# Reordering a block's batches through DRAM, with one expert run over all of them first

## The chip, the cores and the metric

The kernel runs on one core of a Trainium2 chip, as one program and one launch. The metric is device time in microseconds (us), the median of several runs. The engines named below are PE (TensorE), DVE (VectorE), ACT (ScalarE), POOL (GpSimd) and SP (SyncE, which here only issues DMAs); each works through its own queue in order and waits for the others by semaphores.

## The reference

x has 32 batches of 64 tokens with 1024 features, in float32.

```python
x = x + attention(per_batch_mix(x))          # 16 heads, causal, rotary; Wq, Wk, Wv, Wo
h = per_batch_adapter(x)                     # one 1024 x 1024 matrix of 16 for each batch
gate_scores = softmax([h, ratio of mean |h| over two parts of the tokens] @ gate_w + gate_b)
top_val, top_idx = top_k(gate_scores, 2)     # of 3 experts; top_val normalised to sum 1
for i in range(2):
    j = top_idx[:, 0, i]                     # the experts that token 0 of a batch picks
    moe += top_val[..., i:i+1] * expert_out[j, batch]
x = x + moe
# expert e: act_e(h @ w1[e] + b1[e]) @ w2[e] + b2[e]; act: tanh, gelu, silu for e = 0, 1, 2
```

So each batch uses two of the three experts in full, and excludes one. Which ones is known only when the router has run. The reference's own drawn inputs give, for the four blocks of eight batches that the kernel works in (batches of a block numbered 0 to 7):

| block | excludes expert 0 | excludes 1 | excludes 2 | users of 0, 1, 2 | first to last user of 0, 1, 2 |
|---|---|---|---|---|---|
| 0 | 5, 6 | 0 to 4 | 7 | 6, 3, 7 | 0-7, 5-7, 0-6 |
| 1 | 1, 2, 3, 5, 7 | 0, 4, 6 | none | 3, 5, 8 | 0-6, 1-7, 0-7 |
| 2 | 2, 5 | 0, 1, 3, 4, 6, 7 | none | 6, 2, 8 | 0-7, 2-5, 0-7 |
| 3 | 0, 5 | 1, 2, 3, 4, 7 | 6 | 6, 3, 7 | 1-7, 0-6, 0-7 |

## The kernel before

Activations lie with features on the 128 partitions and tokens along the free dimension: `xT` (the residual), `yy` (the adapter's output h, split into a high and a low part), `ha_hi`/`ha_lo` (an expert's hidden layer). A block is 512 tokens. Every float32 product is made of three matmuls of split operands (`three`, L533: high x high, high x low, low x high). A weight **piece** is 128 output features: 128 x 1024 values, 512 KB. SP loads it into one of four slots of `raw` (`fill`, L328: it waits until the piece four places earlier has been split), ACT and DVE split it (`split`, L874; `lo_piece`, L1136), and PE runs its 8 chunks x 3 matmuls (`gemm`, L565).

A block goes through attention in eight slabs. Into the slabs of block i + 1 the adapter pieces of block i are woven (`WOVEN`), one batch of `yy` being finished in each of the first slabs; the last block has no slab to share and does six batches of adapter pieces in a row. Then come the experts (`experts`: PE L762, ACT L991, DVE L1366): for each expert 8 pieces of w1, whose results ACT passes through the activation into `act_t` and DVE multiplies with the batch's coefficients (`scale`, L1371), and 8 pieces of w2, whose results DVE adds to `xT` (`share`, L1387). The pieces of the three experts are numbered f = 0 to 47. The router (`router`, DVE L1218) runs beside the first pieces of expert 0.

Expert e does not run over all 512 tokens. The router's last steps write `spans`: first batch and size of the shortest stretch that holds all users of e, at least `SPAN0` = 4. `for_span` (L306) loads both into registers and branches to one of five bodies, for sizes 8 to 4 in this order in the program, in which matmuls take `size * 64` columns at an offset from a register. Non-users inside the stretch have coefficient zero. Only the first product of expert 0 runs over all eight batches, since the router is not done by then. With the table above the sizes are 8, 4, 7 in block 0, then 7, 7, 8, then 8, 4, 8, then 7, 7, 8.

After a w2 piece of the last expert, POOL's queue stores that part of `xT` (L516, 256 KB in rows of 2 KB); when half of them are stored it loads the next block's `xT` (L522). The output projection of the next block (`project`, PE L670, DVE L1346) adds to that `xT`.

Of the kernel before, what the change touches and what calls it, by code (L numbers as in the profile page):

```python
# [42 lines left out]
NE = 3  # L43
# [50 lines left out]

C_ID, C_TWO, C_SEL, C_MASK, C_ROT, C_ONE, C_EIGHT, C_FROM, C_TO = 0, 128, 192, 320, 448, 512, 516, 520, 528
C_END = C_TO + BB

def shape_constants():  # L100
# [18 lines left out]
    c[:, C_FROM:C_FROM + BB] = BB - np.arange(BB)  # L119
    c[:, C_TO:C_TO + BB] = 1 + np.arange(BB)  # L120
# [33 lines left out]
def build(nc, x_pairs, x_cols, ids_mix, ids_adapter, mix_w, wq, wk, wv, wo, adapter_w, gate_w,  # L154
          gate_last, gate_b, w1, b1, w2, b2, consts, out):
    ctx = ExitStack()
    with ctx:
# [57 lines left out]
        spans = sb("spans", [1, 2, NE], I32)  # L215
# [22 lines left out]
        picked, used, first_in, last_in = small(2, 2, NE * NP), small(NE, NP, 2), small(NE, BB), small(NE, BB)  # L238
        s_from, s_to, s_sum, s_size, s_end = (small(NE) for _ in range(5))
# [49 lines left out]
        spans_ready = sem("spans_ready")  # L289
# [37 lines left out]
        def _(sp):  # L327
            def fill(pos, s, src):  # L328

                sp.wait_ge(w_hi, pos + 1)  # L330
                sp.wait_ge(w_lo, pos + 1)
                sp.dma_start(raw[:, s, :], src).then_inc(raw_ready[s], 16)
# [53 lines left out]
            def fill_wo(pos0, js, blk):  # L386

                ids = [sp.value_load(ida[0:1, bass.ds(blk * BB + b, 1)], min_val=0, max_val=15)
                       for b in range(FIRST)]
                for j in js:  # L390
                    b, c = WO[j]
                    fill(pos0 + j, j % RING, wo[c, :, :] if b == "o" else adapter_w[ids[b] * NC + c, :, :])

            sp.wait_ge(const_landed, 16 * N_CONST)
            fill_wo(POS_O0, range(6), 0)
# [4 lines left out]
            fill_wo(POS_O0, range(6, NWO), 0)  # L400

            def iteration(i, last):
                if not last:
                    mixw = sp.snap(i + 2)
                k = Counts(sp, i, last)
                if not last:
# [9 lines left out]
                if last:  # L416
                    firsts = [adapters(b) for b in range(FIRST, BB)]
                    for off in range(NWOVEN * NC):
                        fill(k.pos + off, off % RING, adapter_w[firsts[off // NC] + off % NC, :, :])
                else:  # L420
# [12 lines left out]
                for e in range(NE):  # L433
                    for j, w in enumerate((w1, w2)):
                        with sp.Fori(0, NC // RING) as g:
                            for s in range(RING):
                                fill(k.pos + (g * RING + (k.f0 + (e * 2 + j) * NC + s)), s,
                                     w[g * RING + (e * NC + s), :, :])
                if not last:
# [6 lines left out]
                    fill_wo(k.pos + POS_O, range(NWO), i + 1)  # L446
# [7 lines left out]
        def _(pool):  # L454
# [43 lines left out]
            def iteration(i, last):  # L498
# [10 lines left out]
                for n in range(NC):  # L509

                    use = k.fuse[n % 2] + NF // 2 - NC // 2 + n // 2
                    done = k.use[n % 2] + (use + 2)
                    if not last:
                        done = pool.snap(done)
                    pool.wait_ge(drained[n % 2], done)
                    pool.dma_start(out[i, :, n, :], xT[:, n, :]).then_inc(out_stored[n // HC], 16)  # L516
                    if not last and n in (HC, NC - 1):

                        h = int(n == NC - 1)
                        c = slice(h * HC, h * HC + HC)  # L520
                        pool.wait_ge(out_stored[h], i * (16 * HC) + 16 * HC)
                        pool.dma_start(xT[:, c, :], x_cols[i + 1, :, c, :]).then_inc(xT_landed[h], 16)  # L522
# [4 lines left out]
            for h in range(2):  # L527
                pool.wait_ge(out_stored[h], 16 * HC * NBLK)
# [3 lines left out]
        def _(pe):  # L532
# [229 lines left out]
            def experts(k):  # L762
# [52 lines left out]
                for e in range(NE):  # L815
                    for p in range(NP):
                        mm = pe.matmul(banks[:, CB[e], p * P:p * P + P], coef_w[:, e, p, :],
                                       ident, start=True, stop=True)
                mm.then_inc(coef_spread, 1)
                chunks(3 % RING, GB[1], "yy", range(HC, NC)).then_inc(gemm_done, 1)  # L820
                pe.wait_ge(spans_ready, k.i + 1)
                for f in range(4, NC):
                    expert_piece(k, f, 0)
                for e in range(NE):
                    def pieces(first, n):
                        for j in range(int(e == 0), 2):
                            with pe.Fori(0, NC // RING) as g:
                                for s in range(RING):
                                    expert_piece(k, (e * 2 + j) * NC + s, g,
                                                 (act_hi, act_lo, k.act + e * NC) if s == 0 and j == 1 else None,  # L830
                                                 (first, n))

                    for_span(pe, k, e, pieces)
# [36 lines left out]
        def _(act):  # L870
# [120 lines left out]
            def experts(k):  # L991
# [4 lines left out]
                def activate(e, f, g, func):  # L996
                    act.wait_ge(gemm_done, k.pos + (g * RING + (k.f0 + f + 1)))
                    act.activation(act_t[:, f % 2, :], banks[:, GB[f % 2], :], func,  # L998
                                   bias=b1_t[:, e, bass.ds(g * RING + f % NC, 1)])\
# [15 lines left out]
                activate(0, 0, 0, ACT.Tanh)  # L1015
# [3 lines left out]
                activate(0, 1, 0, ACT.Tanh)  # L1019
# [6 lines left out]
                activate(0, 2, 0, ACT.Tanh)  # L1026
                scaled_hi(0, 1, 0)
                scaled_hi(0, 2, 0)
                for m in range(3, NC):
                    split_ahead(m)  # L1030
                    activate(0, m, 0, ACT.Tanh)
                    scaled_hi(0, m, 0)
                for e, func in enumerate((ACT.Tanh, ACT.Gelu, ACT.Silu)):
                    if e > 0:
                        with act.Fori(0, NC // RING) as g:
                            for s in range(RING):
                                split_ahead(e * 2 * NC + s, g)
                                activate(e, e * 2 * NC + s, g, func)
# [92 lines left out]
        def _(dve):  # L1131
# [86 lines left out]
            def router(k):  # L1218
# [76 lines left out]
                for edge, col in ((first_in, C_FROM), (last_in, C_TO)):  # L1295
# [271 lines left out]
```

## Time and profile before

| | us |
|---|---|
| median of 3 runs (lowest, highest) | 2394.57 (2393.28, 2398.83) |
| the profiled execution: device time | 2405.0 |
| its span, first to last instruction | 2403.4 |
| PE busy / DVE / ACT / POOL | 2242.6 / 1447.9 / 1048.5 / 402.7 |
| DMA queue of SP: moved, share of 16 engines' time | 311.26 MB, 39.2% |

The profile's clock is the TensorE clock that was granted (1.00 is the upper of its two levels, 2.4 GHz; the mean of this execution is 0.964). A stage is best cut at the last addition to `xT` of each expert, since that instruction ends the expert's last piece.

### The profile page before, as it was taken

How to read it: one execution, taken by the hardware profiler on the slowest of the kernel's cores; microseconds unless marked ns; L12 is line 12 of the kernel's file. 1: busy time of each engine (PE TensorE's matmuls, PEld its weight loads, DVE VectorE, ACT ScalarE, POOL GpSimd, SP SyncE). 2: the span in 40 equal slices, each digit the busy share in tenths (PEclk: the TensorE clock that was granted, in tenths of full speed). 3: DMA queues.
4: the chain of work that ended last, by engine and by line, in shares of the span. 5: the costliest groups of instructions: out<-in, count | busy, mean ns of one | idle time of the engine just before them, and what ended most of it. 6: DMA issues, size and time to landing. Idle time of an engine off the chain costs nothing.

```text
span 2403.4 us, 35606 instructions
## 1 busy us (share of the span) xinstructions
PE 2242.6 (93%) x11394; PEld 1888.8 (79%) x11394; DVE 1447.9 (60%) x1737; ACT 1048.5 (44%) x1378; POOL 402.7 (17%) x243
## 2 busy tenths in 40 slices
PE   9998999999789999999989999999996999789998
PEld 7776887778689787787888878778786877568987
DVE  5665778865355648876544464887654446755433
ACT  3333655533333445553343244555334425743431
POOL 3451133330000023441000002344100000000000
PEclk9999999999889979999999997999998999999999
DMA  4223555522235535542322553554233356833322
GB/s 156 70 70 126 200 190 174 175 75 97 74 122 202 182 129 193 184 141 70 115 86 86 192 189 119 193 185 140 70 106 95 117 167 221 291 128 115 97 88 71
DMA packets 91439, 330.67 MB, mean 138 GB/s; under 512 B 13284, under 2 KB 13284, under 8 KB 89188
## 3 DMA queue, kind: packets, MB, share of 16 engines
q1 hardware_dynamic: 87524, 311.26, 39.2%
q0 software_dynamic: 3712, 16.78, 1.9%
q8 instruction: 118, 1.93, 0.4%
q14 instruction: 85, 0.70, 0.1%
HBM read 319.61 MB, written 8.39 MB: 136 GB/s over the span
## 4 chain that ended last, share of the span: by engine, by line
PE 62%; DVE 12%; issue 10%; ACT 6%; POOL 5%; DMA 3%; DVEq 0%; ACTq 0%; SPq 0%; POOLq 0%
PE banks L534 19%; PE banks L536 18%; PE banks L535 18%; DVE w_lo_t L1134 5%; POOL scratch L478 3%; DMA raw<-in_adapter_w 3%; ACT w_hi_t L872 2%; PE banks L642 2%; PE banks L643 2%; DVE row_max L1186 1%; DVE scratch L1182 1%; PE banks L660 1%; POOL scratch L480 1%; DVE row_sum L1190 1%; PE banks L774 1%
## 5 line engine op out<-in xcount | busy, mean ns | idle before, releaser
L1134 DVE TENSOR_TENSOR w_lo_t<-raw,w_hi_t 128x1024 fp32r<-128x1024 f32 x576 | 743.6, 1312 | 91.6 <-ACT w_hi_t L872 67.5
L872 ACT ACTIVATE w_hi_t<-raw 128x1024 fp32r<-128x1024 f32 x576 | 593.1, 1054 | 362.1 <-PE banks L536 312.0
L534 PE MATMUL banks<-ha_hi,w_hi_t 128*128 128x512 f32 (+1 forms) x1536 | 588.2, 383 | 11.4 <-DVE xT L1398 5.5
L535 PE MATMUL banks<-ha_lo,w_hi_t 128*128 128x512 f32 (+1 forms) x1536 | 580.5, 378 | 0.0
L536 PE MATMUL banks<-ha_hi,w_lo_t 128*128 128x512 f32 (+1 forms) x1536 | 580.3, 378 | 0.0
L534 PEld LDWEIGHTS banks<-ha_hi,w_hi_t 128*128 128x128 f32 x1536 | 292.4, 190 | 67.2 <-issue 12.6
L534 PE MATMUL banks<-yy,w_hi_t 128*128 128x512 f32 (+1 forms) x768 | 290.7, 379 | 54.5 <-issue 49.5
L536 PEld LDWEIGHTS banks<-ha_hi,w_lo_t 128*128 128x128 f32 x1536 | 292.3, 190 | 48.0
L535 PEld LDWEIGHTS banks<-ha_lo,w_hi_t 128*128 128x128 f32 x1536 | 292.6, 191 | 45.8
L535 PE MATMUL banks<-yy,w_hi_t 128*128 128x512 f32 (+1 forms) x768 | 287.5, 374 | 0.0
L536 PE MATMUL banks<-yy,w_lo_t 128*128 128x512 f32 (+1 forms) x768 | 286.9, 374 | 0.0
L642 PE MATMUL banks<-w_hi_t,yy 128*128 128x512 f32 x512 | 210.2, 411 | 27.5 <-DVE w_lo_t L1134 23.8
L1377 DVE TENSOR_TENSOR scratch<-scratch,banks 128x512 f32<-128x512 f32 x96 | 65.6, 687 | 279.6 <-ACT scratch L998 274.8
L516 POOL DMA_DIRECT2D out<-xT x32 | 17.4, 545 | 1169.1 <-DVE xT L1398 1169.1
L534 PEld LDWEIGHTS banks<-yy,w_hi_t 128*128 128x128 f32 x768 | 150.2, 196 | 78.6 <-issue 52.2
L643 PE MATMUL banks<-w_lo_t,yy 128*128 128x512 f32 x512 | 201.7, 394 | 0.0
L467 POOL TENSOR_TENSOR raw<-qk_land 128x512 f32<-128x512 f32 x64 | 109.1, 1705 | 469.8 <-DVE w_lo_t L1134 279.2
L536 PEld LDWEIGHTS banks<-yy,w_lo_t 128*128 128x128 f32 x768 | 149.8, 195 | 21.2
L535 PEld LDWEIGHTS banks<-yy,w_hi_t 128*128 128x128 f32 x768 | 150.3, 196 | 20.3
L1398 DVE TENSOR_TENSOR xT<-banks,xT (+2 forms) x96 | 59.5, 619 | 168.3 <-PE banks L536 163.1
L642 PEld LDWEIGHTS banks<-w_hi_t,yy 128*128 128x128 f32 x512 | 97.0, 190 | 67.1 <-issue 32.7
L468 POOL TENSOR_TENSOR raw<-qk_land 128x512 f32<-128x512 f32 x64 | 129.9, 2030 | 0.0
(137 smaller groups left out, 2750.4 us busy)
## 6 DMA issues: line engine op xcount, KB each, us to landing
raw<-in_adapter_w SPq DMA_DIRECT2D x256, 512.0 KB, 4.3
raw<-in_w SPq DMA_DIRECT2D x192, 512.0 KB, 3.4
qk_land<-in_wq SPq DMA_DIRECT2D x32, 512.0 KB, 5.5
qk_land<-in_wk SPq DMA_DIRECT2D x32, 512.0 KB, 6.0
raw<-in_wv SPq DMA_DIRECT2D x32, 512.0 KB, 4.5
raw<-in_wo SPq DMA_DIRECT2D x32, 512.0 KB, 4.5
scratch<-in_x_pairs SPq DMA_DIRECT2D x8, 1024.0 KB, 7.1
xT<-in_x_cols POOLq DMA_DIRECT2D x8, 1024.0 KB, 6.7
```

What stands on the lines that cost most here:

```text
L467: pool.tensor_tensor(r[:, :, :, 0, :], even, odd, ALU.add)
L468: pool.tensor_tensor(r[:, :, :, 1, :], even, odd, ALU.subtract).then_inc(raw_ready[s], 16)
L478: pool.tensor_tensor(pr, pr, wide(row_max[:, :], P), ALU.subtract).then_inc(sm_shift, 1)
L534: pe.matmul(dst, l_hi, r_hi, start=start, stop=False)
L535: pe.matmul(dst, l_hi, r_lo, start=False, stop=False)
L536: return pe.matmul(dst, l_lo, r_hi, start=False, stop=stop)
L642: pe.matmul(banks[:, pair[half], :], still, w_hi_t[:, s, w], start=(c == 0), stop=False)
L643: mm = pe.matmul(banks[:, pair[half], :], still, w_lo_t[:, s, w], start=False, stop=(c == NC - 1))
L872: return act.activation(dst, src, ACT.Copy)
L1134: return dve.tensor_tensor(dst, src, hi.bitcast(F32), ALU.subtract)
L1377: dve.tensor_tensor(scaled_t[:, f % 2, :], act_t[:, f % 2, :], banks[:, CB[e], :], ALU.mult).then_inc(act_scaled, 1)
L1398: dve.tensor_tensor(xT[:, m, w], banks[:, GB[f % 2], w], xT[:, m, w], ALU.add)\
```

## The change

Expert 2 runs first, over all eight batches and without a branch. Meanwhile the batches of the block are given new places: those that exclude expert 0 first, then those that exclude 2, then those that exclude 1. The users of expert 1 are then the first places and those of expert 0 the last ones, and `spans` holds their number (at least 4). `yy` is saved to DRAM batch by batch as it is made and read back in the new order when expert 2's first product is done; `xT` is saved piece by piece as expert 2's second product is added and read back in the new order before expert 0's second product. Coefficients of experts 0 and 1 are spread straight into the new order. The output is stored batch by batch from the new places, now by SP's queue.

```diff
+FFN_ORDER = (2, 0, 1)
 def build(...):
+        slots = sb("slots", [1, BB], I32)
+        y_dram = nc.dram_tensor("y_dram", [P, NC, BB, 2, T], F32, kind="Internal").ap()
+        x_dram = nc.dram_tensor("x_dram", [P, NC, BB, T], F32, kind="Internal").ap()
...
 # SP
+            def save_y(k, b):
+                sp.wait_ge(y_hi, k.batch + (b + 1))
+                sp.wait_ge(y_lo, k.batch + (b + 1))
+                sp.dma_start(y_dram[:, :, b, :, :], yy[:, :, b, :, :].bitcast(F32)).then_inc(y_saved, 16)
...
+                        if c == 5:                                   # last block, after adapter piece 5
+                            save_y(k, b - FIRST)
...
+                            if piece == 7 and m == 0:                # other blocks, in the slabs
+                                save_y(k, 0)
+                                save_y(k, 1)
+                            if piece == 6 and 2 <= m:
+                                save_y(k, m)
+                            if piece == "v" and m == NWOVEN:
+                                save_y(k, NWOVEN)
...
+                for f in range(2 * NC - 2):
+                    ffn_fill(f)
+                    if last and f == 4:
+                        save_y(k, BB - 2)
+                    if f == (9 if last else 4):
+                        save_y(k, BB - 1)
+                ffn_fill(2 * NC - 2, gate=lambda: sp.wait_ge(spans_ready, routed))
+                slot = [sp.value_load(slots[0:1, b:b + 1], min_val=0, max_val=BB - 1) for b in range(BB)]
+                def y_read():
+                    sp.wait_ge(y_saved, saved)
+                    sp.wait_ge(gemm_done, read)                      # pieces 0 to 7 are done
+                ffn_fill(2 * NC - 1, gate=y_read)
+                for b in range(BB):
+                    sp.dma_start(yy[:, :, bass.ds(slot[b], 1), :, :]..., y_dram[:, :, b, :, :]...).then_inc(y_sorted, 16)
+                for m in range(NC):
+                    ffn_fill(2 * NC + m)
+                    sp.wait_ge(drained[m % 2], done)                 # piece 8 + m is added to xT
+                    sp.dma_start(x_dram[:, m, :, :], xT[:, m, :]...).then_inc(x_saved, 16)
+                ffn_fill(3 * NC)
+                ffn_fill(3 * NC + 1, gate=lambda: sp.wait_ge(x_saved, saved))
+                for b in range(BB):
+                    sp.dma_start(xT[:, :, bass.ds(slot[b] * T, T)], x_dram[:, :, b, :]).then_inc(x_sorted, 16)
...
+                def store(first, n, h):
+                    for b in range(BB):
+                        sp.dma_start(out[i, :, first:first + n, b * T:b * T + T],
+                                     xT[:, first:first + n, bass.ds(slot[b] * T, T)]).then_inc(out_stored[h], 16)
...
+                    for h in range(2):                               # not the last block
+                        fill_wo(k.pos + POS_O, range(h * RING, h * RING + 3), ids)
+                        fill_wo(k.pos + POS_O, (h * RING + 3,), ids, half_shared)
+                        store(h * HC, HC, h)
+                    fill_wo(k.pos + POS_O, range(8, NWO), ids)
...
+                    for m in range(NC):                              # the last block
+                        sp.wait_ge(drained[m % 2], shared(k, 5 * NC + m))
+                        store(m, 1, m // HC)
 # POOL
-                    pool.dma_start(out[i, :, n, :], xT[:, n, :]).then_inc(out_stored[n // HC], 16)
...
 # PE, experts
-                for e in range(NE):
-                    for p in range(NP):
-                        mm = pe.matmul(banks[:, CB[e], p * P:p * P + P], coef_w[:, e, p, :], ident, ...)
+                e = FFN_ORDER[0]
+                for p in range(NP):
+                    mm = pe.matmul(banks[:, CB[e], p * P:p * P + P], coef_w[:, e, p, :], ident, ...)
...
+                expert_piece(k, NC - 3, 0)
+                for b in range(BB):
+                    slot = pe.value_load(slots[0:1, b:b + 1], min_val=0, max_val=BB - 1)
+                    for e in FFN_ORDER[1:]:
+                        mm = pe.matmul(banks[:, CB[e], bass.ds(slot * T, T)], coef_w[:, e, b // 2, :],
+                                       ident[:, half], start=True, stop=True)
+                mm.then_inc(coef_sorted, 1)
...
+                                    if x == 1 and j == 0 and s == 0:
+                                        pe.wait_ge(y_sorted, k.i * (16 * BB) + 16 * BB)
...
+                    if x == 0:
+                        pieces(0, BB)
+                        continue
+                    for_span(pe, k, FFN_ORDER[x], pieces)
 # ACT: activate() takes the function of FFN_ORDER[x]: silu, tanh, gelu
 # DVE, router: eleven steps as before, now for the number of users, a key for each batch and its place
 # DVE, share
+                    if e == 1 and f % RING == 0:
+                        dve.wait_ge(x_sorted, k.i * (16 * BB) + 16 * BB)
```

## Rows read from the trace of the kernel before

**Rows 1.** The page's busy time of each engine, share of the span, instructions.

```profile
PE 2242.6 (93%) x11394; PEld 1888.8 (79%) x11394; DVE 1447.9 (60%) x1737; ACT 1048.5 (44%) x1378; POOL 402.7 (17%) x243
```

**Rows 2.** The page's chain that ended last, share of the span by engine.

```profile
PE 62%; DVE 12%; issue 10%; ACT 6%; POOL 5%; DMA 3%; DVEq 0%; ACTq 0%; SPq 0%; POOLq 0%
```

**Rows 3.** Groups by line and shape, PE: matmuls with fewer than 512 columns.

```profile
L534 PE MATMUL banks<-ha_hi,w_hi_t 128*128 x448 | 157.0, 351 | 9.5 <-DVE xT L1398 5.5 <-DVE ha_lo L1134 3.7 <-issue 0.2
...
L534 PE MATMUL banks<-yy,w_hi_t 128*128 x320 | 113.3, 354 | 47.6 <-issue 42.6 <-ACT scratch L998 5.0
```

**Rows 4.** Busy time by stage: length, engines with instructions, PEclk, DMA share, GB/s.

```profile
580.30:623.90 43.60, 42.76 (x189) 35.08 (x187) 22.94 (x27) 11.10 (x11) 0.00 (x0) 1.00 0.33 110
623.90:697.30 73.40, 54.04 (x384) 53.07 (x384) 37.74 (x49) 31.08 (x37) 0.00 (x0) 0.84 0.35 109
697.30:782.20 84.90, 80.72 (x385) 74.29 (x386) 39.26 (x48) 30.75 (x36) 4.39 (x8) 0.96 0.49 165
1162.30:1201.40 39.10, 38.19 (x189) 35.05 (x187) 22.43 (x27) 11.17 (x12) 0.00 (x0) 1.00 0.37 122
1201.40:1290.30 88.90, 80.91 (x384) 74.42 (x384) 39.41 (x49) 31.91 (x37) 0.00 (x0) 0.94 0.29 96
1290.30:1383.20 92.90, 89.50 (x389) 73.92 (x390) 39.91 (x48) 30.52 (x36) 4.36 (x8) 0.98 0.44 146
1763.00:1806.60 43.60, 42.75 (x189) 35.08 (x187) 22.97 (x27) 11.11 (x11) 0.00 (x0) 1.00 0.34 110
1806.60:1879.00 72.40, 53.50 (x386) 52.00 (x387) 37.72 (x49) 31.02 (x37) 0.00 (x0) 0.86 0.36 110
1879.00:1966.70 87.70, 87.30 (x386) 71.96 (x385) 39.94 (x49) 30.76 (x36) 4.36 (x8) 1.00 0.43 135
2180.50:2219.60 39.10, 38.20 (x189) 35.06 (x187) 22.43 (x27) 11.17 (x12) 0.00 (x0) 1.00 0.38 122
2219.60:2305.30 85.70, 79.83 (x384) 73.52 (x384) 39.41 (x48) 31.88 (x37) 0.00 (x0) 0.96 0.31 99
2305.30:2396.50 91.20, 88.95 (x384) 73.14 (x384) 36.25 (x45) 26.57 (x32) 3.77 (x7) 0.98 0.22 72
```

**Rows 5.** The same view of three short stretches, same columns.

```profile
10.00:13.00 3.00, 3.00 (x8) 1.33 (x8) 3.00 (x2) 0.87 (x1) 2.69 (x2) 1.00 0.08 16
676.40:697.30 20.90, 20.09 (x144) 19.88 (x144) 16.01 (x22) 7.29 (x7) 0.00 (x0) 0.86 0.56 176
2040.00:2110.00 70.00, 53.69 (x236) 37.51 (x236) 49.87 (x43) 50.87 (x69) 0.00 (x0) 0.97 0.87 291
```

**Rows 6.** Lines 309 and 318 on PE's sequencer: loads and branches, ns min/median/max.

```profile
L309 PEldq TENSOR_LOAD <-spans x1: 492/492/492, 575.3 to 575.3; - x1
...
L318 PEldq COMPARE_BRANCH  x3: 3297/3694/4641, 619.1 to 629.6; - x3
...
L318 PEldq COMPARE_BRANCH  x3: 64/69/3947, 695.8 to 696.1; - x3
```

**Rows 7.** Timeline of PE: start, length, line, tile, [idle before, its end].

```profile
552.06 2.94 PE L817 MATMUL banks<-cst,scratch 128*128 128x128 f32 x24 [0.93 <-DVE scratch L1285]
...
635.07 0.57 PE L534 MATMUL banks<-yy,w_hi_t 128*128 x1 [12.02 <-issue]
...
700.82 0.74 PE L534 MATMUL banks<-yy,w_hi_t 128*128 x1 [4.26 <-issue]
```

**Rows 8.** Timeline of ACT, the last block's router, same columns.

```profile
2137.50 1.28 ACT L1017 ACT_TABLE_LOAD   x1
```

**Rows 9.** Timeline of SP's DMA issues at the program's start, same columns.

```profile
3.78 9.26 SPq L351 DMA_DIRECT2D qk_land<-in_mix_w  x8
...
14.46 0.43 SPq L366 DMA_DIRECT2D gw_last<-in_gate_last  x1
14.93 0.43 SPq L367 DMA_DIRECT2D gb<-in_gate_b  x1
```

**Rows 10.** Timeline of DVE and POOL at the program's end, same columns.

```profile
2395.77 0.69 DVE L1398 TENSOR_TENSOR xT<-banks,xT 128x512 f32<-128x512 f32 x1 [4.09 <-PE banks L536]
2396.76 0.54 POOL L516 DMA_DIRECT2D out<-xT  x1 [4.90 <-DVE xT L1398]
```

More of the change, by code:

```diff
@@ L327, in _, with held, fill @@
         def _(sp):
-            def fill(pos, s, src):
-                sp.wait_ge(w_hi, pos + 1)
-                sp.wait_ge(w_lo, pos + 1)
+            def held(value):
+                return value if isinstance(value, int) else sp.snap(sp.compute_val(value))
+            def fill(pos, s, src, gate=None):
+                split = held(pos + 1)
+                if gate is not None:
+                    gate()
+                sp.wait_ge(w_hi, split)
+                sp.wait_ge(w_lo, split)
                 sp.dma_start(raw[:, s, :], src).then_inc(raw_ready[s], 16)
@@ L384, in _, with first_ids, fill_wo @@
             fill((NC - 1) * SLAB0 + 2, 2, wv[NC - 1, :, :])
-            def fill_wo(pos0, js, blk):
-                ids = [sp.value_load(ida[0:1, bass.ds(blk * BB + b, 1)], min_val=0, max_val=15)
-                       for b in range(FIRST)]
+            def first_ids(blk):
+                return [sp.value_load(ida[0:1, bass.ds(blk * BB + b, 1)], min_val=0, max_val=15)
+                        for b in range(FIRST)]
+            def fill_wo(pos0, js, ids, gate=None):
                 for j in js:
                     b, c = WO[j]
-                    fill(pos0 + j, j % RING, wo[c, :, :] if b == "o" else adapter_w[ids[b] * NC + c, :, :])
+                    fill(pos0 + j, j % RING, wo[c, :, :] if b == "o" else adapter_w[ids[b] * NC + c, :, :], gate)
             sp.wait_ge(const_landed, 16 * N_CONST)
-            fill_wo(POS_O0, range(6), 0)
+            ids0 = first_ids(0)
+            fill_wo(POS_O0, range(6), ids0)
             sp.wait_ge(pt_done, 2 * NC)
@@ L399, in _, with shared @@
             load_x(1, 2)
[L400 removed]
+            fill_wo(POS_O0, range(6, NWO), ids0)
+            def save_y(k, b):
+                sp.wait_ge(y_hi, k.batch + (b + 1))
+                sp.wait_ge(y_lo, k.batch + (b + 1))
+                sp.dma_start(y_dram[:, :, b, :, :], yy[:, :, b, :, :].bitcast(F32)).then_inc(y_saved, 16)
+            def shared(k, f):
+                return held(k.use[f % 2] + (k.fuse[f % 2] + f // 2 + 2))
             def iteration(i, last):
@@ L405, in iteration @@
                 k = Counts(sp, i, last)
+                saved = sp.snap(i * (16 * BB) + 16 * BB) if not last else (i + 1) * 16 * BB
                 if not last:
@@ new lines, in iteration @@
+                for f in range(3 * NC + 2, 4 * NC):
+                    ffn_fill(f)
+                for x2j in (4, 5):
+                    with sp.Fori(0, NC // RING) as g:
+                        for f in range(RING):
+                            ffn_fill(x2j * NC + f, g)
+                def store(first, n, h):
+                    for b in range(BB):
+                        sp.dma_start(out[i, :, first:first + n, b * T:b * T + T],
+                                     xT[:, first:first + n, bass.ds(slot[b] * T, T)]).then_inc(out_stored[h], 16)
@@ L508, in iteration @@
                     zero_mix()
[L509 to L515, printed above, removed]
-                    pool.dma_start(out[i, :, n, :], xT[:, n, :]).then_inc(out_stored[n // HC], 16)
-                    if not last and n in (HC, NC - 1):
-                        h = int(n == NC - 1)
+                if not last:
+                    for h in range(2):
                         c = slice(h * HC, h * HC + HC)
-                        pool.wait_ge(out_stored[h], i * (16 * HC) + 16 * HC)
+                        pool.wait_ge(out_stored[h], i * (16 * BB) + 16 * BB)
                         pool.dma_start(xT[:, c, :], x_cols[i + 1, :, c, :]).then_inc(xT_landed[h], 16)
@@ L1030, in experts @@
                     split_ahead(m)
-                    activate(0, m, 0, ACT.Tanh)
+                    activate(0, m, 0)
                     scaled_hi(0, m, 0)
-                for e, func in enumerate((ACT.Tanh, ACT.Gelu, ACT.Silu)):
+                for e in range(NE):
                     if e > 0:
@@ L1307, in router @@
                 yield
+            dve.memset(spans[:, 0, 1:2], 0)
             dve.sem_inc(w_lo, RING)
```

112 lines of the change are left out of this document (68 added, 44 removed).

## The prediction

> **What bounds the kernel now.** I read the page first: PE is busy for 93% of the span [rows 1], and the chain that ended last lies on PE for 62% and on "issue", time that no shown wait explains, for 10% [rows 2]. So columns taken off PE come off the time unless something replaces them. Then I cut the expert stages at each expert's last addition to xT [rows 4]: three rows a block, the first only expert 0's second product, the others 16 pieces each. Dividing gives the price of a piece: 43.6/8 = 5.45 us at size 8, 39.1/8 = 4.89 at size 7, 20.9/7 = 2.99 at size 4 [rows 4, 5]. It falls almost in proportion to the columns, so at size 4 PE is still the limit, not the weights' load or split. For sizes 6 and 5, which no row has, I take 4.25 and 3.6 from the line through 4 and 7. The sizes in the table agree with the trace: a product has 64 matmuls of each of the three kinds, and the 448 and 320 short ones [rows 3] are 7 second and 5 first products, just those that the table has below 8.
>
> A stage is longer than its 16 pieces. Size 8 with no wait before it has 87.7 - 87.2 = 0.5 us over; size 7 after one idle stretch of 4.26 us has 84.9 - 78.2 = 6.7; size 4 after one of 12.02 us has 73.4 - 47.8 = 25.6 [rows 4, 7]. These stretches end by "issue". The sequencer shows why: a branch that jumps over bodies takes 3.3 to 4.6 us, one that falls through 0.07 [rows 6]. Block 0 goes from body 8 to body 4 by three far jumps and to body 7 by one. Expert 0's loads began at 575.3, some 5 us before its first matmul [rows 6]: the sequencer runs a piece ahead and hides one jump there. The remainder beyond the idle time, 2.4 us at size 7 and 13.6 at size 4, goes with a lower granted clock in those stages (0.84 at size 4, between the levels 1.2 and 2.4 GHz) [rows 4], and with the boundaries between loops, which a shorter piece hides less.
>
> **The change, term by term.** Counted in batches per product, the old sizes are 8+8+4+4+7+7 = 38, 45, 40 and 45, together 168; the new order 2, 0, 1 has 8, 6, 4 in blocks 0, 2 and 3 and 8, 4, 5 in block 1, so 36, 34, 36, 36 = 142. The 26 units are 15%.
>
> Stages, by size and jumps. Expert 2's second product: 43.6 in each block (size 8, no branch). Expert 0 at size 6: 16 x 4.25 = 68 plus 3.5 (one far jump, mostly hidden by the sequencer's lead, and small boundaries) = 71.5. Expert 1 at size 4 after it: three far jumps (out of body 6, two into body 4), so 47.8 + about 13 idle + 13.6 = 74; 72 in the last block. Block 1: size 4 after two jumps partly hidden 65, size 5 after one jump 16 x 3.6 + 4.3 + 8 = 70.
> - block 0: 43.6 + 71.5 + 74 = 189 against 201.9: -13
> - block 1: 43.6 + 65 + 70 = 179 against 220.9: -42
> - block 2: 189 against 203.7: -14
> - block 3: 43.6 + 71.5 + 72 = 187 against 216.0: -29
>
> That is **-98**. If the boundaries cost nothing more the bound is -120; if sizes 5 and 6 lose as much as size 4 (13.6 instead of about 3 and 8), -60.
>
> What is added, first the DMAs. From rows 5, loads in 4 KB rows use a share of 0.87 for 291 GB/s, so all engines would move 334; the mix weights, in 256-byte rows, use 0.08 for 16 GB/s, so 200. For 512-byte rows I take 263, between them. Per block, 4.2 MB of yy go out and come back in 512-byte rows (16 us each way), 2.1 MB of xT go out in 2 KB rows (about 6 us) and come back in 256-byte rows (10.5 us), and 2.1 MB of output go in 256-byte rows.
> - yy comes back on SP's queue behind fill 15, about 2.5 us after piece 7, and expert 0 needs it 41 us later. In those 43.6 us the engines have weights for 0.33 of the time (14 us), yy 16 and the saves of xT 6: 36 of 44. Behind the reads wait the fills from 16 on, each needed some 27 us or more later. The new waits on SP (spans, saves, drained sums) end before the fill behind them is due. Cost 0.
> - xT comes back from 2.5 us after piece 17, and DVE's first addition of expert 0 wants it some six or seven pieces later: 25 us at size 6, 18 at size 4. 0 in three blocks; +4 in block 1, where fills queue behind it.
> - Output: for the first half SP waits for piece 43, and POOL loads the next xT only behind the stores: 2.5 + 5 to 10 + 8 us, against 17.5 until the projection's first addition and 8 more until PE starves. +1 in each of three blocks.
> - yy saves in the slabs: 8 of 0.5 MB in each of three blocks, where shares are near 0.5. I take +3 in all; 0 if hidden, +45 if each delays a fill by its 1.9 us.
> - yy saves of the last block: six stand among adapter pieces that already use 0.87 of the engines [rows 5]. 6 x 0.52 MB at 263 GB/s is 12 us, **+13**; 0 to 30.
> - The end: 64 stores instead of 8. SP took 9.26 us for eight small issues that each load a register, and 0.43 to 0.47 for plain ones [rows 9]. At some 0.55 eight take 4.4 us, more than a piece of 2.99. So SP ends about 8 x 4.4 - 7 x 3 = 14 us after the last sum, where POOL issued 0.3 us after it [rows 10]. **+12**; +6 at 0.43, +50 at 1.16.
>
> Then the engines.
> - Coefficients: PE drops 16 of the 24 small matmuls that took 2.94 us [rows 7], and adds 32 shorter ones and 8 register loads of some 0.5 us behind piece 5. The sequencer's lead of 5 us covers most of it. +2.5 a block, **+10**; 0 to +32.
> - ACT: silu and the router's exp may need a table load each, 1.28 us [rows 8], on the router's chain; the four instead of twelve matmuls ahead of the first scaling gain as much. +3 in all, 0 to +10.
> - DVE's router has eleven last steps as before. POOL only loses its stores.
>
> Sum: -98 + 4 + 3 + 3 + 13 + 12 + 10 + 3 = **-50**. The profiled execution took 2405.0 us, of which the span is 2403.4; its sum is 2355. The runs' median is 10.4 us lower, so I predict **2345 us**.
>
> **Rivals.**
> 1. *Everything added is hidden.* The lead covers the coefficients and the saves find gaps; only the end (+6) and little else stay. -98 + 11 gives 2308. For it: shares of 0.3 to 0.5 in the expert stages [rows 4]; against it: the last block's adapters at 0.87.
> 2. *Small packets don't flow (slower).* Rows 5 count time in packets, not how fast packets can be made: the most I see is 71 a microsecond at 291 GB/s, and 55 in the mix loads, which wait for their issue. yy and xT need 8192 packets each. At 512 to 780 a microsecond all is hidden; at 200, xT takes 41 us against 25 and 18 (+71), the half stores 20 (+15), the last block's saves +18 and the slabs' +20: about 2465. It decides at some 260 packets a microsecond, where these extras eat the 50 us. At 55 the change would lose over a millisecond; the low share of those loads speaks against that, since their packets took about 20 ns of one engine.
> 3. *The sizes fall but the pieces don't follow.* Jumps, table loads and half clock eat the gain, as size 4 already runs 25 us over: stages at -60, costs of 60, 2394. Against it: only the 13.6 us of size 4 would have to recur at sizes 5 and 6, where one far jump is hidden.
>
> **How the numbers follow.** The forecast, 2315 to 2380, has 0.60; rival 1 has 0.20; rival 2 0.14; rival 3 0.06, most of it within noise. A measurement of this kernel tells 0.2%, about 5 us, from no change. So faster 0.81, same 0.04, slower 0.15. The range holds rival 1, the forecast and rival 3, and stops short of most of rival 2: 2302 to 2412.
>
> **What the profile after will show.** Right: short matmuls of 384, 256 and 320 columns; the stages at 43.6, 71, 74 us, in block 1 at 65 and 70; no PE wait on yy's or xT's return; the adapters of the last block longer by 13 us; SP still issuing 10 us or more after the last sum. Wrong: PE or DVE idle until a DMA from y_dram or x_dram, or ACT waiting for weights behind them (rival 2); slabs longer than before; idle time of over 3 us around the coefficient matmuls of each block.

## The result, and the profile after

The changed kernel takes **2325.82 us** (four runs, 2325.26 to 2326.45) against 2394.69 for the kernel before on the same chip: ratio 0.9703, 95% interval 0.9683 to 0.9724. The profiled execution took 2326.45 us, its span 2324.7, against 2405.0 and 2403.4. The two spans differ by 78.7 us, the medians by 68.9, since the profiled execution of before lay some 10 us above its median. What follows accounts for the 78.7.

The page's lines, to be set against [rows 1, 2]:

```profile
PE 2125.5 (91%) x11458; PEld 1820.6 (78%) x11458; DVE 1440.3 (62%) x1738; ACT 1040.3 (45%) x1373; POOL 385.4 (17%) x211
...
PE 55%; DVE 13%; issue 11%; ACT 8%; POOL 5%; DMA 4%; SPq 2%; ACTq 0%; DVEq 0%; POOLq 0%
```

PE is busy for 117 us less, and the span is only 79 us shorter: a third of the busy time saved came back as idle time of PE. On the chain PE falls from 62% to 55%, and "issue", DVE, ACT, DMA and SP's queue rise by a per cent or two each.

The same twelve stages as in [rows 4] (length; busy time of PE, weight loads, DVE, ACT, POOL; granted clock; DMA share; GB/s), three for each block:

```profile
586.10:629.80 43.70, 42.78 (x189) 35.10 (x187) 22.98 (x27) 9.89 (x10) 0.00 (x0) 1.00 0.80 246
629.80:705.90 76.10, 69.72 (x384) 69.04 (x384) 38.77 (x48) 28.02 (x34) 0.00 (x0) 0.96 0.50 142
705.90:779.40 73.50, 53.45 (x388) 52.09 (x389) 37.48 (x48) 29.60 (x36) 0.00 (x0) 0.88 0.44 141
1161.80:1205.50 43.70, 42.84 (x189) 35.13 (x188) 22.97 (x27) 9.88 (x11) 0.00 (x0) 1.00 0.80 246
1205.50:1270.10 64.60, 51.38 (x384) 50.99 (x384) 37.79 (x48) 27.11 (x34) 0.00 (x0) 0.87 0.57 161
1270.10:1339.10 69.00, 62.10 (x387) 61.00 (x388) 38.07 (x49) 30.11 (x36) 0.00 (x0) 0.93 0.49 161
1720.60:1764.30 43.70, 42.83 (x189) 35.13 (x188) 22.97 (x27) 9.89 (x11) 0.00 (x0) 1.00 0.79 246
1764.30:1840.20 75.90, 68.76 (x384) 68.09 (x384) 38.78 (x48) 28.03 (x34) 0.00 (x0) 0.96 0.49 142
1840.20:1907.50 67.30, 52.26 (x388) 51.15 (x389) 37.62 (x48) 29.79 (x36) 0.59 (x1) 0.87 0.42 130
2127.70:2171.30 43.60, 42.83 (x189) 35.13 (x188) 22.93 (x27) 9.79 (x11) 0.00 (x0) 1.00 0.81 247
2171.30:2243.20 71.90, 68.32 (x384) 67.76 (x384) 38.81 (x49) 27.97 (x34) 0.00 (x0) 0.98 0.52 149
2243.20:2311.00 67.80, 51.86 (x384) 51.19 (x384) 34.09 (x46) 25.97 (x32) 0.00 (x0) 0.85 0.31 92
```

Against [rows 4] the blocks change by -8.6, -43.6, -16.8 and -32.7 us, together -101.7. The first row of each block holds the return of yy and the saves of xT: a DMA share of 0.79 to 0.81 where it was 0.33 to 0.38, and a stage of 43.7 us, where [rows 4] have 43.6 at size 8. Of a middle stage one part is PE working (size 6: 384 columns, 0.17 us a matmul) and one is not:

```profile
635.24 0.68 PE L622 MATMUL banks<-yy,w_hi_t 128*128 x1 [6.36 <-issue]
635.72 0.52 PE L623 MATMUL banks<-yy,w_hi_t 128*128 x1
636.04 0.52 PE L624 MATMUL banks<-yy,w_lo_t 128*128 x1
...
641.26 0.33 PE L623 MATMUL banks<-yy,w_hi_t 128*128 x1
641.43 0.33 PE L624 MATMUL banks<-yy,w_lo_t 128*128 x1
...
715.95 0.58 PE L622 MATMUL banks<-yy,w_hi_t 128*128 x1 [10.99 <-issue]
```

This is PE's timeline at the start of expert 0 and of expert 1 in block 0. Before expert 0's first matmul PE waits 6.36 us for nothing that the profile shows, then matmuls start 0.32 us apart, which is 384 columns at the lower of the two levels (1.2 GHz), and after 641 they start 0.173 apart. Busy time of that first stretch and of the rest of the stage, same columns as above:

```profile
635.20:643.00 7.80, 7.76 (x30) 7.77 (x31) 0.00 (x0) 0.58 (x1) 0.00 (x0) 0.63 0.01 2
643.00:705.90 62.90, 61.96 (x356) 61.27 (x355) 38.77 (x48) 27.27 (x33) 0.00 (x0) 1.00 0.60 171
```

The granted clock was 0.63 for 7.8 us after PE had stood still, so 0.37 x 7.8 = 2.9 us of work were lost. 16 pieces of 24 x 0.1733 = 4.16 us are 66.6; with 6.36 and 2.9 that is 75.9 of the 76.1. What PE waited for is on its sequencer (loads of the span and branches, ns min/median/max):

```profile
L316 PEldq TENSOR_LOAD <-spans x1: 307/307/307, 624.9 to 624.9; - x1
...
L325 PEldq COMPARE_BRANCH  x2: 69/2488/4907, 626.2 to 626.4; - x2
...
L925 PEldq MOVE  x1: 38/38/38, 631.3 to 631.3; - x1
```

The branch starts at 626.4, 2.5 us before PE runs dry (635.24 - 6.36 = 628.9), takes 4.9 us and reaches the body's first instruction at 631.3; the first matmul comes only 3.9 us after that. What fills the 3.9 us is not shown, and not every jump has them: between the same two instructions block 2 took 4.1 us and block 3, which runs through another copy of the code, 0.6; in experiment 6 below, which has eight register loads fewer ahead of the body, blocks 0 and 2 took 0.9.

A second stall was not in the prediction. SP's issues, then ACT, DVE and PE on the timeline, late in the same block:

```profile
753.16 0.85 SPq L357 DMA_DIRECT2D scratch<-in_x_pairs  x2
754.96 10.48 SPq L365 DMA_DIRECT2D qk_land<-in_mix_w  x8
766.92 0.87 SPq L346 DMA_DIRECT2D raw<-in_wo  x2
...
770.38 1.06 ACT L975 ACTIVATE w_hi_t<-raw 128x1024 fp32r<-128x1024 f32 x1 [8.89 <-DMA raw<-in_wo]
...
771.47 1.22 DVE L1238 TENSOR_TENSOR w_lo_t<-raw,w_hi_t 128x1024 fp32r<-128x1024 f32 x1 [7.38 <-ACT w_hi_t L975]
...
773.61 0.42 DVE L1511 TENSOR_TENSOR xT<-banks,xT  x1 [0.26 <-DVE xT L1505]
...
774.09 0.58 PE L622 MATMUL banks<-ha_hi,w_hi_t 128*128 x1 [5.01 <-DVE xT L1511]
```

The eight mix loads for the block after next stand ahead of the projection's weights on SP's queue. ACT waits 8.89 us for the projection's first weights. DVE's half of that split follows ACT's, and in DVE's order it stands ahead of an addition to xT that frees banks of PE. So the addition comes at 773.61, and PE, which still had a piece of expert 1 to run, stands still for 5.01.

### The profile page after: what moved, and what is told of

The parts are those of the page before. It is cut to its first block, busy times and chain, and to the rows that moved or that the text cites. A ratio compares the mean times of both kernels' runs of the same rounds, so it can differ in the third digit from the quotient of the medians.

```text
span 2324.7 us, 36100 instructions
## 1 busy us (share of the span) xinstructions
PE 2125.5 (91%) x11458; PEld 1820.6 (78%) x11458; DVE 1440.3 (62%) x1738; ACT 1040.3 (45%) x1373; POOL 385.4 (17%) x211
## 4 chain that ended last, share of the span: by engine, by line
PE 55%; DVE 13%; issue 11%; ACT 8%; POOL 5%; DMA 4%; SPq 2%; ACTq 0%; DVEq 0%; POOLq 0%
PE banks L622 16%; PE banks L624 16%; PE banks L623 16%; DVE w_lo_t L1238 5%; ACT w_hi_t L975 3%; POOL scratch L574 3%; DMA raw<-in_adapter_w 3%; PE banks L730 2%; PE banks L731 2%; DVE row_max L1290 1%; DVE scratch L1286 1%; PE banks L748 1%; POOL scratch L576 1%; ACT scratch L1043 1%; DVE row_sum L1294 1%
## 5 line engine op out<-in xcount | busy, mean ns | idle before, releaser
L622 PE MATMUL banks<-ha_hi,w_hi_t 128*128 128x512 f32 (+1 forms) x1536 | 569.4, 371 | 21.5 <-DVE ha_lo L1238 12.2
L624 PE MATMUL banks<-ha_hi,w_lo_t 128*128 128x512 f32 (+1 forms) x1536 | 560.5, 365 | 0.0
L623 PE MATMUL banks<-ha_lo,w_hi_t 128*128 128x512 f32 (+1 forms) x1536 | 560.4, 365 | 0.0
L622 PE MATMUL banks<-yy,w_hi_t 128*128 (+1 forms) x768 | 268.9, 350 | 72.8 <-issue 63.4
L623 PE MATMUL banks<-yy,w_hi_t 128*128 (+1 forms) x768 | 264.5, 344 | 0.0
L624 PE MATMUL banks<-yy,w_lo_t 128*128 (+1 forms) x768 | 263.9, 344 | 0.0
L622 PEld LDWEIGHTS banks<-yy,w_hi_t 128*128 128x128 f32 x768 | 153.7, 200 | 87.4 <-issue 66.2
L623 PEld LDWEIGHTS banks<-yy,w_hi_t 128*128 128x128 f32 x768 | 153.7, 200 | 9.3
L975 ACT ACTIVATE ha_hi<-scratch 128x512 f32 (+2 forms) x112 | 77.2, 691 | 108.4 <-DVE scratch L1488 103.5
```

Source lines behind the costliest of these rows:

```text
L622: pe.matmul(dst, l_hi, r_hi, start=start, stop=False)
L623: pe.matmul(dst, l_hi, r_lo, start=False, stop=False)
L624: return pe.matmul(dst, l_lo, r_hi, start=False, stop=stop)
L975: return act.activation(dst, src, ACT.Copy)
```

## The experiments

**1. The kernel before once more**, to see how much of 78.7 is the one profile.

> The kernel before, unchanged, for a second profile of it. If the profiled execution's 2405.0 us, 10 us above its own median, was a disturbance of that one execution, this profile's device time lies at 2393 to 2399 and the 10 us can be found in one stretch when the two are cut at the same instructions. If the profiler itself costs this kernel 10 us, it is again near 2405.

2399.1 us (span 2397.5), beside a median of 2399.79 for the same kernel on that chip. So profiling does not cost 10 us; the first profile had caught a long execution. The stages of the second add up to 836.4 us where [rows 4] have 842.5. Most of that sits in stages that begin with a jump. Block 0's middle one, for example, in the second profile:

```profile
624.40:695.40 71.00, 53.08 (x384) 51.49 (x384) 37.67 (x49) 30.99 (x37) 0.00 (x0) 0.88 0.34 113
```

The same instructions took 73.40 in [rows 4]. A stage with a jump differed by some 2 us between the two; a difference of that size in one profile proves nothing. Against this second profile the changed kernel's stages are 95.6 us shorter and its span 72.8. The runs shared three baselines: the kernel before had a median of 2399.79 us beside experiments 1 to 4, 2401.5 beside 5 to 8 and 2398.24 beside 9. Gains over the changed kernel are therefore given by ratio as well, against its 0.9703.

**2 and 3. Both kernels with full spans**, so that the change's machinery stands alone:

```diff
-SPAN0 = 4
+SPAN0 = 8
```

> The kernel before with SPAN0 = 8: every expert runs over all eight batches and there are no bodies to branch over. My theory (time follows the columns and the jumps): expert stages of 43.7, 88.5 and 88.5 us in each block, together 883 instead of 842.5, so about 2435 us. Rival (jumps and boundaries eat what short stretches give): 2395 or less.

> The changed kernel with SPAN0 = 8: reordering, both trips through DRAM, sorted coefficients and the stores all stay, only the sizes are 8. It prices what was added. My theory: the same 883 us of stages plus 20 to 35 us of added costs over the run above, so 2455 to 2470. Rival A (the gain comes from running expert 2 first without a branch, not from sizes): at or below the run above. Rival B (the trips cost much and the sizes gave over 130): 60 us or more above the run above.

Before: 2421.54 us, ratio 1.0091 (1.0074 to 1.0108). After: 2443.21, ratio 1.0188 (1.0169 to 1.0207). Both lie some 12 us below what was expected, 2435 and 2455 or more, as the eight middle and last stages took 87 us each and not 88.5, at full clock in both kernels; block 0's middle one, first of before, then of after:

```profile
624.10:711.10 87.00, 87.00 (x386) 72.03 (x385) 39.91 (x48) 31.91 (x37) 0.00 (x0) 1.00 0.29 97
```

```profile
627.70:714.70 87.00, 87.00 (x386) 72.06 (x385) 39.89 (x49) 27.96 (x34) 0.00 (x0) 1.00 0.43 124
```

Two things follow. The machinery costs 21.7 us, so the new order without shorter stretches is a loss. None of the cost lies in these stages: by the two traces 9.8 us are in the last block's adapters, 6.6 around the coefficients in expert 2's first product, 5.8 ahead of that product in the other blocks. And the old spans earned only 22 us (0.9% of 2399.79), where 168 instead of 192 units of 43.6 / 8 = 5.45 us [rows 4] are worth 131: 42.6 us went into idle openings [rows 3], and 10.3 into the three projections behind the stages, which take 162.9 us in all with full spans and 173.2 without; the rest went into lower clock and further waits inside the stages, which this does not separate. The new spans earn 1.0188 - 0.9703, which is 4.9% or 116 us, of the 272 that 50 units are worth.

**4. Bodies laid out from size 4 upward**, so that the sizes that come up most fall through or jump less far:

```diff
-                middle = (low + high + 1) // 2
-                with eng.If(size >= middle):
-                    choose(middle, high)
+                middle = (low + high) // 2
+                with eng.If(size <= middle):
+                    choose(low, middle)
                 with eng.Else():
-                    choose(low, middle - 1)
+                    choose(middle + 1, high)
```

> The changed kernel with the bodies of each branch laid out from size 4 up instead of from 8 down, nothing else. My theory (far jumps of PE's sequencer make the idle time ahead of the stages): expert 1's stage in blocks 0, 2 and 3 takes one far jump instead of three, its idle time falls from 11 to 3 or 4 us and the clock drops less; block 1 gains one jump net. In all 25 to 35 us less than the changed kernel, about 2295. Rival (the idle time is the wait for yy, coefficients or weights, and the jumps only fill it): within 5 us of 2326.

2293.52 us, ratio 0.9553 (0.9537 to 0.9568). The group of matmuls that open experts 0 and 1 (count, busy us, mean ns, idle before them and what ended it), after and with the new layout:

```profile
L622 PE MATMUL banks<-yy,w_hi_t 128*128 x512 | 167.1, 326 | 71.3 <-issue 63.4 <-ACT scratch L1102 7.9
```

```profile
L622 PE MATMUL banks<-yy,w_hi_t 128*128 x512 | 165.5, 323 | 35.7 <-issue 27.7 <-ACT scratch L1102 8.0
```

No matmul was taken away, only the order of the bodies in the program was changed. Idle time by "issue" falls by 35.7 us, and the time by 32 (by ratio 1.5%, 36). Expert 1's opening in block 0 falls from 10.99 us to 3.26. Block 1's middle stage, whose size 4 is now the first body, shows no idle time at its start and takes 54.0 instead of 64.6; its last stage, of size 5, now has two far jumps ahead of it instead of one (4.2 us out of body 4, 3.4 into body 5), starts after 7.96 us of idle time instead of 4.11 and takes 72.6 instead of 69.0. So the far jump is shown to be the cause of the idle openings. The two numbers agree in part by chance: in the traces the twelve stages get 40.8 us shorter together, the three projections behind them 12.4 longer and the end 4.1; why the projections grow was not tried.

**5. The mix loads moved ahead of the last expert's fills** (the tokens stay):

```diff
+                with sp.If(i < NBLK - 2):
+                    load_mix(early, i + 3)               # early = i + 2
                 for x2j in (4, 5):                       # fills of expert 1
...
-                        load_x(blk, i + 3)
+                        load_tokens(blk)
```

> Only the order on SP's queue is changed: the next-but-one block's mix weights (8 issues that each load a register, 10.5 us) go out ahead of the last expert's first fills instead of ahead of the projection's; the two x tiles stay where they were. Theory (the mix loads held the fills behind them in blocks 0 and 1, where the last expert is too short to cover them): last stage of block 0 from 73.6 to about 67, that of block 1 from 69.0 to about 64, blocks 2 and 3 unchanged; 2325.8 - 12 = 2314 us. Rival (the token loads, or the weights' own bandwidth, hold the fills): the idle stretch stays, at most -4, 2322 or more.

2316.89 us, ratio 0.9657 (0.9635 to 0.9679), 9 us less than the change alone (by ratio 0.5%, 11). The last stages of blocks 0 and 1 fall as expected, to 67.7 and 64.3, but block 1's middle one grows from 64.6 to 68.0:

```profile
1237.52 10.24 SPq L365 DMA_DIRECT2D qk_land<-in_mix_w  x8
1248.29 9.82 SPq L346 DMA_DIRECT2D raw<-in_w  x6
...
1251.76 1.06 ACT L980 ACTIVATE w_hi_t<-raw 128x1024 fp32r<-128x1024 f32 x1 [5.60 <-DMA raw<-in_w]
```

There size 4 is the middle expert, and the loads now hold the weights in that stage. The theory stands (it is the issues on SP's queue that cost), with the addition that beside the pieces of size 4 there they cost again, 3.4 us.

**6. Coefficients without register loads:**

```diff
-                    slot = pe.value_load(slots[0:1, b:b + 1], min_val=0, max_val=BB - 1)
+                    slot = b
```

> PE no longer loads the eight places into registers: the coefficients of the other two experts go to the batches' old places, so experts 0 and 1 scale by the coefficients of other batches and their part of the output is changed. The 32 small matmuls and the wait for the sort stay. Theory (the eight register loads and the offsets computed from them make the late piece among expert 2's first product, 9.5 us where it was 5.45): that gap falls by some 3 us a block, 2325.8 - 12 = 2314 us. Rival (the matmuls and their wait for the router are the price): within 2 us of 2325.8.

2321.97 us (2314.24 to 2332.17), ratio 0.9679 (0.9639 to 0.9718): not to be told from the change alone by the time. The trace decides: in blocks 0 to 2 ACT's activation of the piece behind the coefficients ends 9.06 us after that of the piece ahead of it, instead of 9.36 to 9.59. The theory wanted 3 us and falls. The matmuls themselves, on PE's timeline, after and without the loads (the code has 16, and the trace shows each of these float32 matmuls as two records):

```profile
570.17 3.25 PE L917 MATMUL banks<-cst,scratch 128*128 128x64 f32 x28
573.68 0.65 PE L917 MATMUL banks<-cst,scratch 128*128 128x64 f32 x4 [0.25 <-issue]
```

```profile
567.41 3.68 PE L917 MATMUL banks<-cst,scratch 128*128 128x64 f32 x32
```

A record takes 0.115 us although it has 64 columns; the old ones of 128 columns took 2.94 / 24 = 0.122 [rows 7]. Halving the columns saved next to nothing: 16 records more are 16 x 0.12 = 1.9 us a block. Each record has a weight load of its own, of 128 x 128 whatever the columns, and in the changed kernel 28 of these took 3.34 us back to back, 0.12 each; that the loads set the pace fits, but was not tried. The register loads ran ahead on the sequencer.

**7. Trips through DRAM with the bytes taken out** (one feature chunk of yy each way, and of xT):

```diff
-  y_dram[:, :, b, :, :], yy[:, :, b, :, :]        # and the read back, likewise
+  y_dram[:, 0:1, b, :, :], yy[:, 0:1, b, :, :]
-  x_dram[:, m, :, :], xT[:, m, :]
+  x_dram[:, m, 0:some, :], xT[:, m, 0:some * T]   # some = 8 for m = 0, else 1
-  xT[:, :, slot[b] * T ...], x_dram[:, :, b, :]
+  xT[:, 0:1, slot[b] * T ...], x_dram[:, 0:1, b, :]
```

> The trips through DRAM keep every issue and every wait but move one feature chunk of eight of yy, and about a fifth of xT on the way out and an eighth on the way back, so seven eighths of the activations keep their old places and experts 0 and 1 compute on other batches there. What goes away is the bytes and packets. Theory (the bytes cost only in the last block's adapters, where the loads already fill the engines, and some 5 us in block 1 behind the read of xT): adapters of the last block back from 120.8 to about 113, in all -8 to -13, 2313 to 2318 us. Rival (the trips also slow the weights of the expert stages): stages shorter by 3 us or more in each block, -20 or more, below 2306. If issues and waits are all of the price: within 2 us of 2325.8.

2316.7 us (2306.95 to 2324.32), ratio 0.9639 (0.9604 to 0.9674), -9 us, by ratio -15, with an interval of 8 us to either side. The profiled run spent 10 us more in the program's first stretch, which has none of these trips; behind it, the adapters of the last block, from the projection's last sum to the first activation, fall from 120.8 to 115.3 (112.7 before), and block 1's middle stage from 64.6 to 60.9. The adapters, after and with the small trips:

```profile
1961.90:2082.70 120.80, 87.80 (x381) 60.65 (x380) 68.77 (x61) 73.76 (x105) 0.00 (x0) 0.92 0.78 263
```

```profile
1965.20:2080.50 115.30, 89.90 (x381) 62.93 (x380) 69.24 (x61) 74.19 (x105) 0.00 (x0) 0.88 0.74 247
```

That is 5.5 and 3.7 us: of 50 MB of trips the bytes taken out had cost some 9 us in all, in the two places where the prediction looked for them. Elsewhere no difference stands out from what stages with a jump vary by.

**8. The new layout and the early mix loads together** (both diffs above):

> Bodies laid out from size 4 upward, as in the run of that alone (2293.5 us), and the mix loads moved as in this call's run of that alone. If the two costs are separate the gains add: 2293.5 - 12 = about 2282 us, last stages of 59 in block 0 and about 65 in block 1. If the shorter jumps only uncovered the loads: no more than -4, 2290.

2286.01 us, ratio 0.9526 (0.9497 to 0.9556): 7.5 us below the layout alone (6.5 by ratio), more than the 4 of the second case and less than the 12 of the first. Block 0's last stage is 58.7, as expected, but block 1's is 68.0 and not 65, and block 1's middle one is 56.0 instead of 54.0.

**9. The mix loads beside the pieces of size 8** (new layout):

```diff
                 for f in range(2 * NC - 2):
+                    if f == 9 and not last:
+                        with sp.If(i < NBLK - 2):
+                            load_mix(early, i + 3)
                     ffn_fill(f)
```

> Bodies laid out from size 4 upward, and the mix loads now ahead of expert 2's tenth fill (f = 9), where pieces take 5.45 us and SP is some four pieces (22 us) ahead of PE. Theory (10.5 us of issuing costs what it exceeds the lead of four pieces less the load of one; at size 8 that is nothing): last stages of blocks 0 and 1 as short as with the loads ahead of expert 1 (58.7 and 68.0), and block 1's middle stage back from 56.0 to 54.0; expert 2's stages stay at 43.7 and its first product at 47.8; 2280 to 2286 us, ratio 0.950 to 0.953. Rival (the issues cost wherever they stand): expert 2's first product or second one longer by 5 us or more in blocks 0 and 1, and no gain on the 0.9553 of the layout alone.

2285.67 us, ratio 0.9521 (0.9493 to 0.9549). On SP the eight loads take as long as ever, ACT's waits for the projection's weights are gone, and block 1's middle stage is back at 54.0:

```profile
543.08 10.42 SPq L365 DMA_DIRECT2D qk_land<-in_mix_w  x8
```

```profile
702.50:761.50 59.00, 51.66 (x384) 50.80 (x384) 37.82 (x49) 29.81 (x36) 0.59 (x1) 0.91 0.55 183
1189.00:1243.00 54.00, 48.01 (x377) 47.61 (x375) 37.72 (x48) 27.19 (x34) 0.00 (x0) 0.94 0.66 191
1243.00:1311.90 68.90, 59.27 (x384) 58.54 (x384) 38.34 (x48) 30.17 (x36) 0.59 (x1) 0.93 0.52 173
```

Expert 2's first product (47.8) and second one (43.7) did not grow, so the theory of the lead holds in the stages. In time the better place brought nothing: against the run with the loads ahead of expert 1 it is the same, 2285.67 and 2286.01. This version is 4.8% below the kernel before and 1.9% below the change.

## Why the prediction was right, and where it missed

The time lies inside the range and inside the forecast's own 2315 to 2380, but between the forecast of 2345 us, 19 above it, and rival 1 (all hidden, 2308), 18 below. The main mechanism was right: columns come off PE and off the time, 116 us of it by experiments 2 and 3, and the trips are nearly hidden. What was added cost 21.7 us with full spans, and 23.0 by all rows of the table below but the first, nearer to rival 1's 11 than to the forecast's 48. Against rival 1 stands that the coefficients and the saves were not hidden but cost 6.5, and 5.1 and 8.1 in the slabs and beside the last block's adapters; rival 3 is refuted by the stages.

**Rival 2 is refuted by the packets.** It decided at 260 packets a microsecond. SP's issues of the two returns:

```profile
593.54 13.09 SPq L495 DMA_DIRECT2D yy<-y_dram  x8
...
653.85 8.68 SPq L506 DMA_DIRECT2D xT<-x_dram  x8
```

Each moves 8192 rows. The last of yy landed at 611.9 (18.4 us, 445 a microsecond), the last of xT at 666.4 (12.6 us, 650). ACT then waited for weights behind yy for 5.6 us at 613.83, where 4.38 is its usual wait, and PE did not, as the trip's slack of 41 us said; behind xT in block 1 ACT waited 3.02 us at 1241.64 and PE 5.09 at 1245.98, which is the +4 of the forecast and the 3.7 that the small trips gave back.

Term by term, span against span (stretches between the same instructions in both traces):

| term | forecast | measured |
|---|---|---|
| stages, with the +4 of xT's return | -94 | -101.7 |
| projections between blocks, with the stores | +3 | -6.0 |
| slabs (saves) and table loads | +6 | +5.1 |
| last block's adapters | +13 | +8.1 |
| end | +12 | +6.8 |
| coefficients | +10 | +6.5 |
| program's start | 0 | +2.5 |
| sum | -50 | -78.7 |

The stages came so close in part by luck. The three of expert 0 at size 6 took 223.9 us where the forecast's add up to 214.5, and the three of expert 1 behind them 208.6 instead of 220. What each of the two steps had wrong:

- **Expert 0's jump, a step that failed.** "One far jump, mostly hidden by the sequencer's lead" gave 71.5; blocks 0 and 2 took 76.1 and 75.9, and only block 3, with 3.57 us idle, 71.9. In block 0 the sequencer was 4.0 us ahead and spent 1.5 on loading the span, so 2.5 were left for the jump, not 5; the branch took 4.9 us, beyond the 3.3 to 4.6 of [rows 6], and the way to the first matmul another 3.9; then the clock stood at its lower level. The size of the miss varies: in experiment 6 the same two stages took 73.9 and 72.3. The Trainium skill ("Advanced Engine Details and Errata", Control Flow Timing) gives about 108 ns for a compare-and-branch. A branch that fell through took 69 ns here, which is below that; those over bodies took 3.5 to 5.5 us, and here the measurement decides.
- **Expert 1, mis-sized the other way.** Forecast 74 after three far jumps; 67.3 in block 2, with 11.26 us idle. The 13.6 us over the idle time that I carried over from the old size 4 shrank to 67.3 - 47.8 - 11.3 = 8.2. The traces show most of the 5 us. In the old stage of block 0 PE stood still for 7.4 us more behind its opening (2.32, 1.68 and 3.40), in the new one of block 2 for 4.6 (2.60, 1.65 and 0.34), and 75 matmuls of the old one started at the lower level's pace, 0.213 us apart instead of 0.12, against 51 in the new: some 2 us more. The wait that went, before and after:

```profile
676.47 0.58 PE L534 MATMUL banks<-ha_hi,w_hi_t 128*128 x1 [3.40 <-DVE xT L1398]
```

```profile
1888.90 0.38 PE L622 MATMUL banks<-ha_hi,w_hi_t 128*128 x1 [0.34 <-DVE xT L1511]
```

- **The price of size 4, misread.** The 20.9 us of [rows 5] hold 144 matmuls, which are six pieces and not seven, and the first of them ran at the lower level. At full clock 24 x 0.12 = 2.88 us is a piece, not 2.99. The stage's own total went into the forecast whole, so this moved only what was called piece and what remainder.
- **The mix loads, not seen.** They were there before and hid behind pieces of size 7 and 8: ACT waited 5.88 us for the same weights, where 3.8 is its usual wait, and the stage of 84.9 showed little of it. In block 0 the stall brings expert 1 from about 67 to 73.5, by chance the forecast's 74: right number, wrong working. The prediction costed the queue for what it moved, and not for what stood on it already beside pieces that became half as long.
- **Coefficients.** 1.4 to 2.0 us a block, not 2.5, and not by the register loads.
- **Stores.** Hidden: with full spans the three projections took 54.3 us each in both kernels. That they got shorter here by 0.4 to 3.7 us is then not the stores' doing; why was not tried. DVE did wait 8.03 us for the new xT at 789.12 in block 0.
- **The end.** 47 issues took 22.49 us, 0.48 each and not 0.55, so SP was done 11.4 us after the last sum (2299.94 + 22.49 - 2311.0), not 14:

```profile
2299.94 22.49 SPq L517 DMA_DIRECT2D out<-xT  x47
```

The Trainium skill ("DMA: Bandwidth & Descriptors", Specifications) has shorter transfers than 512 bytes read, modified and written. These stores are such, and the 64 of the last block, 32 KB each, land a median 1.5 us after their issue, with SP's issuing as the limit, so they cannot show whether the rule holds. The return of xT is such a transfer too: twice the forecast's 10.5 us would be 21, and from first issue to last landing it took 12.6. The doubling is not seen there, and the 6 us that it would have added were not there.

Of the signs named ahead, these came true: the columns of 384, 320 and 256, 43.6 in the first stages, 65 and 69 in block 1, SP still issuing at the end. The stages of 71 and 74 did not, and PE did wait behind the return of xT in block 1. Of the wrong ones, "ACT waiting for weights behind" the trips did occur, for 5.0 to 5.6 us in blocks 0 to 2, little over the usual 4.38, and cost nothing except in block 1; "slabs longer" too, by 0.7 to 2.8 us; idle time around the coefficient matmuls did not, it was 0.25 us in block 0.

## What to carry to other kernels

Halving the work of a stage also halves the time that hid everything beside it: list what stands on each queue next to that stage, not only what the change puts there, and move long runs of small issues away from the stages that become short (here 7.5 to 9 us). Where a size picks one of several bodies, lay out the likely ones first: here the order of five bodies was worth half as much as the whole reordering. And cost tiny matmuls by their count: here half the columns saved next to nothing.

## What the hardware showed that I had not expected

- A branch over bodies took 3.5 to 5.5 us on PE's sequencer, and from the target's first instruction to the first matmul another 0.6 to 4.1 passed, by where the body lay; after the 6.36 us of idle time in block 0 the granted clock was 0.63 for 7.8 us.
- Float32 matmuls of 64 columns took 0.115 us for each of their two records, and those of 128 columns 0.122.
- SP's issue of a 512 KB read in 512-byte rows took 13.09 / 8 = 1.6 us on average, against 0.33 for a single load of 512 KB of weights; the 32 KB stores took 0.48.
